# Self-attention block: the row maxima reach the scores by a VectorE addition, in place of a fourth TensorE pass, and the parts of a block change their order

## The chip, the cores and the metric

The kernel runs on one core of one Trainium2 chip. The metric is the device time of the whole program in microseconds. Five instruction streams run beside one another and meet only at semaphores: TensorE (matmuls, PE in the profile; PEld is its weight load), VectorE (DVE), ScalarE (ACT), GpSimd (POOL) and SyncE (SP), which issues the DMAs. Each stream runs in the order in which it is written.

## The reference

For each of 16 images with 512 channels and 32 x 32 = 1024 positions:

```python
h = group_norm(x, norm_w, norm_b)            # 32 groups
q, k, v = qkv_w @ h + qkv_b                  # 8 heads of 64 channels
attn = softmax(q.T @ k * 64 ** -0.5)         # 1024 x 1024 for each head
out = proj_w @ (attn @ v) + proj_b + x
```

All of it is in fp32.

## The kernel before, in words

One step `t` is a pair of heads of one image, so there are 64 steps (`T`). The first 5 and the last few are written out, the others run in a loop of 8 steps. To keep fp32 accuracy with fp16 matmuls, q, k, the normalised input, the attention output and the weights are each held as a high and a low fp16 part (`q_hi`, `q_lo`, ...), and a product is made of three passes: high x high, high x low, low x high.

The scores of a step are computed transposed, keys on the 128 partitions and 512 queries along the row, both heads beside one another: a tile `u` of 16 is 128 x 1024. `qh` is the half of the queries, `kt` the block of keys. The softmax needs, for each query, its maximum over all keys. It is found ahead of time from an approximate product of `q_hi` and `k_hi` alone (`max_tile`, line 444), 16 tiles per step, each reduced by VectorE (`reduce_max`, 831) with `negate=True`; `max_columns` (836) then takes the smaller of two halves into `neg_both`. Before the change, ScalarE scales these 128 x 8 numbers to fp16 (`max_columns`, 618), SP copies them into a row on one partition per head (`max_rows`, 308), and `scores` (455) adds them to the score in PSUM by a fourth pass, a matmul of a constant row of 64s (`m_weights`) with that row:

```python
473  mm = pe.matmul(score[u % 2][:, h, :], m_weights[r, :], m_rows[r, cols], start=False, stop=True)
```

ScalarE takes the exponential from PSUM into `prob` (8 slots, line 629), GpSimd adds up the exponentials over the keys (`add_keys`, 915), and TensorE multiplies them with v in fp32 (`values`, 476) into the bank `pv`. Scores are double buffered (`score0`, `score1`).

A step is run in 8 blocks `b`. TensorE's block (`pair`, 507) is, in this order: one maximum tile, two score tiles, one more maximum tile, a "side" product for another step (`side_product`, 430: half of q, k or v of the next step, or half of an output projection, in the order K1, V0, Q0, V1, Q1, O0, K0 of the step after the next, O1), and in even blocks four `values` tiles at the end. The bank `side` is single: before a side product `side_read` (421) waits until the one before has been read out, which for the q and k groups means the low half that VectorE makes (`side_low`, 817) from what ScalarE has made (`side_out`, 592: `k_hi`, or `q_hi` and then `q_rest`). In block 3, `max_tile` needs `q_hi` of Q0, the side product of block 2 (line 523), so TensorE waits there for ScalarE.

VectorE's block has its two `reduce_max` and, in this or that block, `max_columns`, the statistics of an image tile six steps ahead, its normalisation (`normalise`, 743) and, last, `side_low`. `group_product` and `group_spread` (376, 381) are two tiny fp32 matmuls of the group norm, once per step each. `key_totals` (489) sums the key sums over partitions at the end of block 0. SP's queue (`pair`, 344) is a strict list: load of x, column sums, inverse sums and their broadcast to `denom` (321), maxima of the second half, residual loads, maxima of the first half of the next step, stores.

Of the kernel before, what the change touches and what calls it, by code (L numbers as in the profile page):

```python
# [20 lines left out]

M_SCALE = 64.0
# [29 lines left out]
def build_attention_block(nc, x, norm_w, norm_b, qkv_w, qkv_b, proj_w, proj_b, ident_in, group_in, out):  # L52
# [28 lines left out]
    value_rows = nc.dram_tensor("value_rows", [2, C], F32, kind="Internal").ap()  # L81
    inverse_sums = nc.dram_tensor("inverse_sums", [4, HALF], F32, kind="Internal").ap()

    with ExitStack() as ctx:
# [19 lines left out]
        q_rest = [sb(f"q_rest{i}", [P, HALF]) for i in range(2)]  # L104
# [5 lines left out]
        m_rows = sb("m_rows", [P, L], F16)  # L110
        m_weights = sb("m_weights", [P, P], F16)
# [14 lines left out]
        neg_cols = [sb(f"neg_cols{i}", [P, 2, QT], F16) for i in range(2)]  # L126
        exp_bias = sb("exp_bias", [P, 1])
        bias_w = sb("bias_w", [P, RT])
# [87 lines left out]
        s_mcols = sem("s_mcols")  # L216
        s_mrows = sems("s_mrows")
# [60 lines left out]
        def _(sp):  # L278
# [29 lines left out]
            def max_rows(t, qh):  # L308

                wait_passed(s_mcols, t.at(2, qh + 3))  # L310
                cols = slice(qh * HALF, (qh + 1) * HALF)
                for h in range(2):
                    sp.dma_start(m_rows[D * h : D * h + 1, cols], neg_cols[qh][:, h, :]).then_inc(s_mrows[qh], 16)
# [23 lines left out]
            def store(o):  # L337
                for qh in range(2):
                    wait_passed(s_y, o.at(2, 2 + qh + 1))
                    sp.dma_start(out_tiles[ds(o.at(1), 1), :, qh * HALF : (qh + 1) * HALF].rearrange("a p l -> p (a l)"), y_tile[qh][:]).then_inc(s_out[qh], 16)  # L340

            max_rows(Step(None, 0), 0)

            def pair(t, par, before, qkv, ahead, norm, proj):
                if norm:
                    wait_passed(s_hlo, t.at(1, AHEAD))
                    load_x(t + AHEAD)
                if before:
                    sum_columns(t - 1)
                if before:  # L350
                    denominators(t - 1)
                max_rows(t, 1)
                if proj:
                    load_residual(t - PAIRS)
                if qkv:
                    max_rows(t + 1, 0)
                if proj:
                    store(t - PAIRS)

            def flush():  # L360
                last = Step(None, T - 1)
                sum_columns(last)
                denominators(last)
                for k in range(T - PAIRS, T):
                    load_residual(Step(None, k))
                    store(Step(None, k))
# [6 lines left out]
        def _(pe):  # L373
            pe.wait_ge(s_setup_in, 16 * 6)

            def group_product(m, n=1):

                pe.wait_ge(s_stats, m.at(1, n))
                pe.matmul(maxes[:, 1, 16 : 16 + n], group_mean[:], mean_var[:, 0:n, 0], start=True, stop=True).then_inc(s_gmean, n)

            def group_spread(m, n=1):

                pe.wait_ge(s_spread, m.at(1, n))
                pe.matmul(maxes[:, 1, 24 : 24 + n], group_mean[:], spread[:, 0:n], start=True, stop=True).then_inc(s_gvar, n)
# [70 lines left out]
            def scores(t, par, u):  # L455
# [14 lines left out]
                for h, r in enumerate(half_rows):  # L470
                    pe.matmul(score[u % 2][:, h, :], k_lo[par][r, keys], q_hi[par][r, cols], start=False, stop=False)  # L471
                for h, r in enumerate(half_rows):
                    mm = pe.matmul(score[u % 2][:, h, :], m_weights[r, :], m_rows[r, cols], start=False, stop=True)  # L473
                mm.then_inc(s_full, 1)

            def values(t, par, u):

                qh, kt = divmod(u, LT)
                if u == 0:
                    pe.wait_ge(s_vnew, t.at(2, 2))  # L480
                if kt == 0:
# [7 lines left out]
            def key_totals(t, par, maxes_before):  # L489

                pe.wait_ge(s_maxed, maxes_before)
                pe.wait_ge(s_pool, t.at(14, 21))
                for row in range(4):
                    qh, h = divmod(row, 2)
                    mm = pe.matmul(maxes[ROW * row : ROW * row + ROW, 0, :], ones[:], key_sums[par][qh][:, h, :], start=True, stop=True)  # L495
# [11 lines left out]
            def pair(t, par, before, qkv, ahead, norm, proj):  # L507
                for b in range(BLOCKS):
# [10 lines left out]
                    if measured:  # L519
                        if b == 1 and before:  # L520
                            pe.wait_ge(s_zrow, t.at(1))
                        if b == 3:
                            pe.wait_ge(s_qkhi, t.at(4, 4 + 3))
                        if b == 3 and norm:
                            pe.wait_ge(s_dve, (t + AHEAD).at(3, 1))
                        if b == 5 and norm:
                            pe.wait_ge(s_vareps, (t + AHEAD).at(1, 1))
# [4 lines left out]
                    scores(t, par, u + 1)  # L532
                    if measured:
                        max_tile(n + 1, of_max[0], of_max[1], of_max[2] + 1)
                    if side_groups(t)[b]:
# [5 lines left out]
                        side_read(*side_before(t, b))  # L541
                        side_product(target, group)
                    if norm and b in (2, 4):
                        pe.wait_ge(s_maxed, n + 2)
                        if b == 2:
                            group_product(t + AHEAD)
                        else:
                            group_spread(t + AHEAD)
                    if b == 0 and before:
                        key_totals(t - 1, 1 - par, n + 2)  # L550
                    if b % 2 == 0 and (b > 0 or before):
                        for back in (4, 3, 2, 1):
                            if b > 0:
                                values(t, par, u - back)
                            else:
                                values(t - 1, 1 - par, 2 * LT - back)

            def flush():
                last = Step(None, T - 1)
                for u in range(2 * LT - 4, 2 * LT):  # L560
# [441 lines left out]
```

## Time and profile before

| | |
|---|---|
| time, three runs | 3722.8, 3723.37, 3725.87 us; median 3723.37 us |
| the profiled execution's own time | 3724.63 us |
| its span, first to last instruction | 3722.8 us |
| busy: TensorE / GpSimd / ScalarE / VectorE | 96 / 74 / 49 / 48 % of the span |
| mean granted clock of TensorE | 0.994 |
| DMA | 39 GB/s, 12.5 % of 16 engines |

Busy time of TensorE counts the time in which at least one matmul is in flight. A matmul's duration is longer than the distance to the next one, because they are pipelined: what a matmul costs in a full stream is the distance of the starts. Two matmuls on different halves of the array run at the same time and are shown as x2.

### The profile page before, as it was taken

Reading aid. Unit: us, or ns where it says so; the run is one execution under the profiler, and the core shown is the slowest. Engines: PE = TensorE matmul, PEld = TensorE weight load, DVE = VectorE, ACT = ScalarE, POOL = GpSimd, SP = SyncE. Lnnn points to the kernel's source line nnn. Section 1 sums busy time; section 2 is a strip of 40 time slices with the busy share of each in tenths; the row PEclk is TensorE's granted clock in tenths of the full one; section 3 lists DMA queues with packets and bytes.
Section 4 is the critical chain, followed back from the end, with each engine's and each line's share of the span. In section 5 each row is a group of like instructions: output and inputs, shape, how many; then the busy total and the mean of one; then the engine's idle time right before and its main releaser. Section 6 shows DMA issues by size and latency. Waiting matters only on the chain.

```text
span 3722.8 us, 69358 instructions
## 1 busy us (share of the span) xinstructions
PE 3585.3 (96%) x25900; PEld 1580.1 (42%) x25900; DVE 1783.5 (48%) x2060; ACT 1813.7 (49%) x2193; POOL 2743.0 (74%) x1407
## 2 busy tenths in 40 slices
PE   1899999999999999999999999999999999999996
PEld 1344444444444444444444444444444444444442
DVE  7454454454444444444444444444444544444440
ACT  1354554554555455455555455455555555554442
POOL 1377777777777777777777777777777777777775
PEclk9999999999999999999999999999999999999998
DMA  2001111111111111111111111111111111111102
GB/s 92 12 18 30 35 36 47 35 38 45 35 38 44 36 38 44 36 38 45 36 38 44 35 39 44 35 38 44 37 37 44 39 35 44 41 33 32 32 27 69
DMA packets 180568, 145.86 MB, mean 39 GB/s; under 512 B 120032, under 2 KB 120288, under 8 KB 180192
## 3 DMA queue, kind: packets, MB, share of 16 engines
q1 hardware_dynamic: 180192, 140.99, 12.5%
q8 instruction: 218, 3.57, 0.4%
q14 instruction: 158, 1.29, 0.1%
HBM read 106.05 MB, written 34.08 MB: 38 GB/s over the span
## 4 chain that ended last, share of the span: by engine, by line
PE 94%; DVE 3%; POOL 1%; DMA 1%; issue 1%; SPq 0%; ACT 0%; POOLq 0%; DVEq 0%; ACTq 0%
PE pv L485 24%; PE side L404 10%; PE side L406 9%; PE side L405 9%; PE maxes L451 8%; PE score L467 6%; PE score L473 6%; PE score L471 6%; PE score L469 6%; PE side L416 3%; PE side L418 3%; PE side L417 3%; PE maxes L495 2%; DVE neg_max L834 1%; POOL key_sums_all L927 1%
## 5 line engine op out<-in xcount | busy, mean ns | idle before, releaser
L927 POOL TENSOR_TENSOR key_sums_all<-key_sums_all,prob_all 128x1024 f32<-128x1024 f32 x768 | 1825.5, 2377 | 810.2 <-ACT prob_all L629 772.7
L834 DVE TENSOR_REDUCE neg_max<-maxes 128x2 f32<-128x1024 f32 x1018 | 1247.3, 1225 | 1217.4 <-PE maxes L451 1217.3
L629 ACT ACTIVATE prob_all<-score,exp_bias 128x1024 f32<-128x1024 f32 x1024 | 1084.9, 1110 | 642.2 <-PE score L473 632.9
L485 PE MATMUL pv<-prob_all,v 128*64 128x512 f32 x4096 | 935.4, 598 | 0.0
L485 PEld LDWEIGHTS pv<-prob_all,v 128*64 128x64 f32 x4096 | 271.1, 136 | 525.9 <-issue 520.2
L451 PE MATMUL maxes<-k_hi,q_hi 64*128 64x512 f16 x2036 | 402.0, 391 | 24.7 <-DVE neg_max L834 18.6
L467 PE MATMUL score<-q_hi,k_hi 64*128 64x512 f16 x2048 | 389.8, 377 | 0.5 <-DMA m_rows<-neg_cols 0.4
L404 PE MATMUL side<-h_hi,w_hi 128*128 128x512 f16 x1016 | 388.6, 382 | 1.4 <-DVE w_lo L783 1.4
L471 PE MATMUL score<-q_hi,k_lo 64*128 64x512 f16 x2048 | 389.8, 376 | 0.0
L473 PE MATMUL score<-m_rows,m_weights 64*128 64x512 f16 x2048 | 389.8, 376 | 0.0
L469 PE MATMUL score<-q_lo,k_hi 64*128 64x512 f16 x2048 | 389.7, 376 | 0.0
L405 PE MATMUL side<-h_lo,w_hi 128*128 128x512 f16 x1016 | 385.8, 380 | 0.0
L406 PE MATMUL side<-h_hi,w_lo 128*128 128x512 f16 x1016 | 385.8, 380 | 0.0
L924 POOL TENSOR_TENSOR key_sums_all<-prob_all 128x1024 f32<-128x1024 f32 x128 | 301.9, 2359 | 75.5 <-ACT prob_all L629 75.4
L416 PE MATMUL side<-w_hi,h_hi 128*128 128x128 f16 x2032 | 348.2, 220 | 0.0
L418 PE MATMUL side<-w_hi,h_lo 128*128 128x128 f16 x2032 | 346.9, 219 | 0.0
L417 PE MATMUL side<-w_lo,h_hi 128*128 128x128 f16 x2032 | 346.9, 219 | 0.0
L451 PEld LDWEIGHTS maxes<-k_hi,q_hi 64*128 64x128 f16 x2036 | 115.5, 110 | 362.1 <-issue 259.0
L635 ACT ACTIVATE o_raw<-pv 128x512 f32<-128x512 f32 x128 | 76.4, 597 | 323.9 <-PE pv L485 323.9
L824 DVE SCALAR_TENSOR_TENSOR k_lo<-side,qk_bias,k_hi 128x512 f16<-128x512 f32 x127 | 95.4, 751 | 273.4 <-ACT k_hi L603 273.4
L416 PEld LDWEIGHTS side<-w_hi,h_hi 128*128 128x128 f16 x2032 | 198.5, 98 | 51.7 <-issue 51.4
L404 PE MATMUL side<-o_hi,w_hi 128*128 128x512 f16 x496 | 190.3, 384 | 19.0 <-POOL o_lo L944 18.9
(113 smaller groups left out, 3642.7 us busy)
## 6 DMA issues: line engine op xcount, KB each, us to landing
denom<-inverse_sums SPq DMA_DIRECT2D x256, 128.0 KB, 2.8
x_res<-in_x SPq DMA_DIRECT2D x128, 256.0 KB, 2.7
out_y<-y_tile SPq DMA_DIRECT2D x128, 256.0 KB, 2.1
x_norm<-in_x SPq DMA_DIRECT2D x58, 512.0 KB, 3.6
m_rows<-neg_cols SPq DMA_DIRECT2D x256, 1.0 KB, 2.0
z_cols<-z_rows SPq DMA_DIRECT2D x256, 2.0 KB, 2.1
prob_all<-in_L_conv_qkv_w SPq DMA_DIRECT2D x3, 1024.0 KB, 12.6
o_hi<-in_x SPq DMA_DIRECT2D x4, 512.0 KB, 5.2
```

The costliest lines, as they stand in the source:

```text
L404: pe.matmul(bank, w_hi[:, c, w0 : w0 + P], r_hi, start=(c == 0), stop=False)
L405: pe.matmul(bank, w_hi[:, c, w0 : w0 + P], r_lo, start=False, stop=False)
L406: mm = pe.matmul(bank, w_lo[:, c, w0 : w0 + P], r_hi, start=False, stop=(c == CT - 1))
L416: pe.matmul(dst, hh, wh, start=(c == 0), stop=False)
L451: mm = pe.matmul(bank[:, h, :], q_hi[par][r, qh * HALF + j : (qh + 1) * HALF : QT], k_hi[par][r, kh * HALF : (kh + 1) * HALF], start=True, ...
L467: pe.matmul(score[u % 2][:, h, :], k_hi[par][r, keys], q_hi[par][r, cols], start=True, stop=False)
L471: pe.matmul(score[u % 2][:, h, :], k_lo[par][r, keys], q_hi[par][r, cols], start=False, stop=False)
L473: mm = pe.matmul(score[u % 2][:, h, :], m_weights[r, :], m_rows[r, cols], start=False, stop=True)
L485: mm = pe.matmul(pv[D * h : D * h + D, :], v[par][:, kt, D * h : D * h + D], prob[u % SLOTS][:, h, :], start=(kt == 0), stop=(kt == LT - 1))
L629: act.activation(prob[u % SLOTS], score[u % 2][:], ACT.Exp, bias=exp_bias[:, 0:1], scale=SCALE).then_inc(s_exp, 1)
L834: dve.tensor_reduce(neg_max[qh][:, :, j, kh], bank[:], AX_X, ALU.max, negate=True).then_inc(s_maxed, 1)
L927: pool.tensor_tensor(acc, acc, prob[u % SLOTS], ALU.add).then_inc(s_pool, 1)
```

## The change

The diff, cut to what the text speaks of. `shift` holds the negated maxima of 512 queries of two heads, the same on every partition; it is made by a store of `neg_both` to DRAM and two broadcasting loads. `shifted` on VectorE adds it to the score on the way from PSUM to `prob`, and the exponential then works in place in `prob`. The group norm's per-image work moves from VectorE to ScalarE. `values` come in every block, two tiles at a time, between the scores and the second maximum tile; `side_read` stands ahead of them; `side_low` is in the block after its product, between the first `reduce_max` and the additions.

```diff
 # SP
-            def max_rows(t, qh):
-                wait_passed(s_mcols, t.at(2, qh + 3))
...
+            def spread_maxima(t, qh):
+                wait_passed(s_mboth, t.at(2, qh + 1))
+                rows_of = neg_rows[2 * qh : 2 * qh + 2, :]
+                sp.dma_start(rows_of.rearrange("h (p j) -> p h j", j=QT), neg_both[qh][:]).then_inc(s_mdram[qh], 16)
+                wait_passed(s_mdram[qh], t.at(16, 32))
                 for h in range(2):
-                    sp.dma_start(m_rows[D * h : D * h + 1, cols], neg_cols[qh][:, h, :]).then_inc(s_mrows[qh], 16)
+                    sp.dma_start(shift[qh][:, h, :], neg_rows[2 * qh + h : 2 * qh + h + 1, :].to_broadcast([P, HALF])).then_inc(s_shift[qh], 16)
 # TensorE
             def scores(t, par, u):
-                if kt == 0:
-                    pe.wait_ge(s_mrows[qh], t.at(32, 64))
-                pe.wait_ge(s_exp, t.at(2 * LT, u + 1))
+                pe.wait_ge(s_sub, t.at(2 * LT, u + 1))
...
-                for h, r in enumerate(half_rows):
-                    mm = pe.matmul(score[u % 2][:, h, :], m_weights[r, :], m_rows[r, cols], start=False, stop=True)
 # TensorE, a block
                     scores(t, par, u)
                     scores(t, par, u + 1)
+                    grouped = norm and b in (2, 4)
+                    if grouped or side_groups(t)[b]:
+                        side_read(*side_before(t, b))
+                    if grouped and b == 2:
+                        group_product(t + AHEAD)
+                    if grouped and b == 4:
+                        group_spread(t + AHEAD)
+                    if b > 0:
+                        values(t, par, u - 2)
+                        values(t, par, u - 1)
+                    elif before:
+                        values(t - 1, 1 - par, 2 * LT - 2)
+                        values(t - 1, 1 - par, 2 * LT - 1)
                     if measured:
                         max_tile(n + 1, of_max[0], of_max[1], of_max[2] + 1)
                     if side_groups(t)[b]:
...
-                        side_read(*side_before(t, b))
                         side_product(target, group)
...
-                    if b % 2 == 0 and (b > 0 or before):
-                        for back in (4, 3, 2, 1):
...
 # ScalarE
             def exponentials(t, u):
...
-                act.activation(prob[u % SLOTS], score[u % 2][:], ACT.Exp, bias=exp_bias[:, 0:1], scale=SCALE).then_inc(s_exp, 1)
+                act.wait_ge(s_sub, t.at(2 * LT, u + 3))
+                act.activation(prob[u % SLOTS], prob[u % SLOTS], ACT.Exp, bias=exp_bias[:, 0:1], scale=SCALE).then_inc(s_exp, 1)
+            def normalise(m, x_tile):
+                act.wait_ge(s_rstd, m.at(1, 1))
+                act.activation(norm_bias[:], neg_mean[:], ACT.Copy, scale=rstd[:, 0:1]).then_inc(s_nbias, 1)
+                act.wait_ge(s_nbias, m.at(1, 1 - AHEAD))
+                act.activation(x_tile, x_tile, ACT.Identity, bias=norm_bias[:, 0:1], scale=rstd[:, 0:1]).then_inc(s_xnorm, 1)
 # VectorE
+            def shifted(t, u):
+                qh, kt = divmod(u, LT)
+                if kt == 0:
+                    dve.wait_ge(s_shift[qh], t.at(32, 32))
+                dve.wait_ge(s_full, t.at(2 * LT, u + 1))
+                dve.wait_ge(s_pv, t.at(2 * LT, u + 1))
+                dve.wait_ge(s_pool, t.at(14, 7 * qh + max(kt, 1)))
+                dve.tensor_tensor(prob[u % SLOTS], score[u % 2][:], shift[qh][:], ALU.add).then_inc(s_sub, 1)
 # VectorE, a block
-                    for e in range(2):
-                        if b < 3 or qkv:
-                            reduce_max(n + e, 0 if 8 <= step < 16 else 1, step % 8 + e)
+                    if measured:
+                        reduce_max(n, qh, step % 8)
+                    if b > 0 and side_groups(t)[b - 1] and side_groups(t)[b - 1][1] < V0:
+                        side_low(*side_groups(t)[b - 1])
+                    shifted(t, 2 * b)
+                    shifted(t, 2 * b + 1)
+                    if measured:
+                        reduce_max(n + 1, qh, step % 8 + 1)
...
-                    if norm and b == 1:
+                    if norm and b == 0:
                         statistics(t + AHEAD, [x_norm[:]])
-                    if side_groups(t)[b] and side_groups(t)[b][1] < V0:
-                        side_low(*side_groups(t)[b])
```

On GpSimd `output_low` goes from block 3 to block 4 and `normed_low` to the head of block 6; ScalarE's `output` moves to blocks 0 and 4. `key_totals` writes into the `pv` bank instead of the bank of the maxima.

## Rows read from the trace of the kernel before

**Rows 1.** The page: busy us, share of the span and instructions of each engine.
```profile
PE 3585.3 (96%) x25900; PEld 1580.1 (42%) x25900; DVE 1783.5 (48%) x2060; ACT 1813.7 (49%) x2193; POOL 2743.0 (74%) x1407
```
**Rows 2.** Waits of TensorE from 600 to 3000 us: total us, times, longest.
```profile
PE maxes L451 <- issue: 3.1, 5, 0.8
```
**Rows 3.** Windows: length, busy us of PE, PEld, DVE, ACT, POOL, then clock, DMA.
```profile
1855.56:1911.12 55.56, 55.56 (x406) 24.52 (x404) 27.12 (x31) 28.16 (x34) 42.90 (x22) 1.00 0.13 39
...
3600.00:3655.00 55.00, 51.91 (x328) 18.55 (x328) 17.19 (x17) 29.99 (x35) 44.81 (x24) 1.00 0.10 30
```
**Rows 4.** Timeline of TensorE, blocks 0 to 3: start us, duration us.
```profile
1850.67 0.38 PE L406 MATMUL side<-h_hi,w_lo 128*128 128x512 f16 x1
1850.98 1.07 PE L495 MATMUL maxes<-key_sums_all,ones 128*32 128x512 f32 x8
...
1855.56 0.41 PE L451 MATMUL maxes<-k_hi,q_hi 64*128 64x512 f16 x2
1855.80 0.38 PE L467 MATMUL score<-q_hi,k_hi 64*128 64x512 f16 x2
...
1857.53 0.38 PE L451 MATMUL maxes<-k_hi,q_hi 64*128 64x512 f16 x2
...
1860.63 0.41 PE L451 MATMUL maxes<-k_hi,q_hi 64*128 64x512 f16 x2
...
1862.60 0.38 PE L451 MATMUL maxes<-k_hi,q_hi 64*128 64x512 f16 x2
1862.91 0.39 PE L404 MATMUL side<-h_hi,w_hi 128*128 128x512 f16 x1
...
1865.29 0.38 PE L406 MATMUL side<-h_hi,w_lo 128*128 128x512 f16 x1
...
1865.72 3.65 PE L485 MATMUL pv<-prob_all,v 128*64 128x512 f32 x16
1869.30 0.41 PE L451 MATMUL maxes<-k_hi,q_hi 64*128 64x512 f16 x2
```
**Rows 5.** Weight loads of the values, two neighbours.
```profile
3654.98 0.14 PEld L485 LDWEIGHTS pv<-prob_all,v 128*64 128x64 f32 x2 [0.29 <-issue]
3655.41 0.14 PEld L485 LDWEIGHTS pv<-prob_all,v 128*64 128x64 f32 x2 [0.29 <-issue]
```
**Rows 6.** Groups by line: the fourth pass, and VectorE's addition out of PSUM.
```profile
L473 PE MATMUL score<-m_rows,m_weights 64*128 64x512 f16 x2048 | 389.8, 376 | 0.0
...
L783 DVE TENSOR_TENSOR w_lo<-score,w_hi 128x512 f16<-128x512 f32 x16 | 11.0, 688 | 4.4 <-ACT w_hi L589 4.4
```
**Rows 7.** Timeline of VectorE in blocks 1 and 2.
```profile
1856.01 1.23 DVE L834 TENSOR_REDUCE neg_max<-maxes 128x2 f32<-128x1024 f32 x1 [3.45 <-PE maxes L451]
...
1867.27 0.75 DVE L828 SCALAR_TENSOR_TENSOR q_lo<-side,qk_scale,q_rest 128x512 f16<-128x512 f32 x1 [0.66 <-ACT q_rest L608]
```
**Rows 8.** Timeline of ScalarE behind the Q0 product of block 2.
```profile
1865.71 0.78 ACT L605 ACTIVATE q_hi<-side,qk_bias,qk_scale 128x512 f16<-128x512 f32 x1 [1.02 <-PE side L406]
1866.52 0.72 ACT L608 ACTIVATE q_rest<-q_hi,qk_bias 128x512 f32<-128x512 f16 x1
```
**Rows 9.** Near the start: TensorE held by a maximum's reduction.
```profile
137.62 1.22 DVE L834 TENSOR_REDUCE neg_max<-maxes 128x2 f32<-128x1024 f32 x1
...
138.90 0.41 PE L451 MATMUL maxes<-k_hi,q_hi 64*128 64x512 f16 x2 [0.63 <-DVE neg_max L834]
```
**Rows 10.** Lines 746 and 824: duration ns min/median/max, first and last start.
```profile
L746 DVE TENSOR_SCALAR x_norm<-x_norm,g_mean,rstd x58: 1860/2027/2032, 168.0 to 3333.1; 128x1024 f32<-128x1024 f32 x58
L746 DVE TENSOR_SCALAR o_hi<-o_hi,g_mean,rstd x4: 806/806/811, 48.4 to 50.6; 128x1024 f32<-128x1024 f32 x4
...
L824 DVE SCALAR_TENSOR_TENSOR k_lo<-side,qk_bias,k_hi x127: 749/751/754, 100.7 to 3575.3; 128x512 f16<-128x512 f32 x127
```
**Rows 11.** DMA issues: KB each, median us from issue to landing.
```profile
denom<-inverse_sums SPq DMA_DIRECT2D x256, 128.0 KB, 2.8
...
inverse_sums<-z_inv SPq DMA_DIRECT2D x64, 8.0 KB, 2.7
```

More of the change, by code:

```diff
@@ L20 @@
 P_SHIFT = 6.0 * float(np.log(2.0))
-M_SCALE = 64.0
 STRIDE = 8
@@ L103, in build_attention_block @@
         y_tile = [sb(f"y_tile{i}", [P, HALF]) for i in range(2)]
-        q_rest = [sb(f"q_rest{i}", [P, HALF]) for i in range(2)]
+        q_rest = sb("q_rest", [P, HALF])
         q_hi = [sb(f"q_hi{i}", [P, L], F16) for i in range(2)]
@@ L109, in build_attention_block @@
         v = [sb(f"v{i}", [P, LT, P]) for i in range(2)]
-        m_rows = sb("m_rows", [P, L], F16)
-        m_weights = sb("m_weights", [P, P], F16)
+        shift = [sb(f"shift{i}", [P, 2, HALF]) for i in range(2)]
         prob_all = sb("prob_all", [P, SLOTS, 2, HALF])
@@ L362, in flush @@
                 sum_columns(last)
+                store(last - PAIRS, 1)
                 denominators(last)
@@ L365, in flush @@
                     load_residual(Step(None, k))
-                    store(Step(None, k))
+                    for qh in range(2):
+                        store(Step(None, k), qh)
             steps(sp, pair, flush)
@@ L470, in scores @@
                 for h, r in enumerate(half_rows):
-                    pe.matmul(score[u % 2][:, h, :], k_lo[par][r, keys], q_hi[par][r, cols], start=False, stop=False)
-                for h, r in enumerate(half_rows):
-                    mm = pe.matmul(score[u % 2][:, h, :], m_weights[r, :], m_rows[r, cols], start=False, stop=True)
+                    mm = pe.matmul(score[u % 2][:, h, :], k_lo[par][r, keys], q_hi[par][r, cols], start=False, stop=True)
                 mm.then_inc(s_full, 1)
@@ L480, in values @@
                     pe.wait_ge(s_vnew, t.at(2, 2))
+                if u == 0 and (t.loop is not None or t.k > 0):
+                    pe.wait_ge(s_zrow, t.at(1))
                 if kt == 0:
@@ L494, in key_totals @@
                     qh, h = divmod(row, 2)
-                    mm = pe.matmul(maxes[ROW * row : ROW * row + ROW, 0, :], ones[:], key_sums[par][qh][:, h, :], start=True, stop=True)
+                    mm = pe.matmul(pv[ROW * row : ROW * row + ROW, :], ones[:], key_sums[par][qh][:, h, :], start=True, stop=True)
                 mm.then_inc(s_z, 1)
@@ L652, in pair @@
                     if b == 1 and before:
+                        total_rows(t - 1)
+                    if norm and b == 2:
+                        spreads(t + AHEAD)
+                    if norm and b == 4:
+                        variance(t + AHEAD)
+                    if norm and b == 6:
+                        normalise(t + AHEAD, x_norm[:])
+                        normed_high(t + AHEAD, x_norm[:])
+                    exponentials(t, 2 * b)
+                    if b == 0 and before:
                         output(t - 1, 1)
-                    if b == 5:
+                    if b == 4:
                         output(t, 0)
-                    exponentials(t, 2 * b)
                     exponentials(t, 2 * b + 1)
-                    if b == 2:
-                        max_columns(t, 1)
-                    if b == 6 and qkv:
-                        max_columns(t + 1, 0)
+                    if b == 3 and before:
+                        output_high(t - 1, 0)
+                        output_high(t - 1, 1)
                     if side_groups(t)[b]:
@@ L949, in pair @@
                         inverse_spread(t + AHEAD)
+                    if norm and b == 6:
+                        normed_low(t + AHEAD, x_norm[:])
                     if b == 0 and side_before_has_output(t):
```

158 lines of the change are left out of this document (65 added, 93 removed).

## The prediction, made before the changed kernel was run

> **What bounds the kernel now.** I read the page's busy shares first, then the waits, then the windows of one step, then the timeline of its blocks. TensorE is busy for 96 % of the span, GpSimd 74 %, the other two under half [rows 1]. Share alone says little, so the waits come next: from 600 to 3000 us TensorE waited five times, 3.1 us in all [rows 2]. One step takes 55.56 us and TensorE is busy in all of it at full clock [rows 3]. So the stream of matmuls is the time, and the change is worth what it takes out of that stream less whatever gaps it puts in.
>
> What a matmul costs is the distance of starts [rows 4]. From the first score matmul of a block at 1855.80 to its second maximum at 1857.53 there are eight pairs: 0.216 us a pair. Changes of kind cost more: maximum to side product 0.31 (1862.60 to 1862.91), side product to an fp32 matmul 0.31 (1850.67 to 1850.98), that is 0.094 over the plain 0.216. A group of four values takes 3.58 to the next maximum; at 0.43 a pair of weight loads [rows 5] eight are 3.44, so 0.14 is the way out of fp32. From the first maximum of a block to its first score is 0.24.
>
> **The matmuls.** The fourth pass has 2048 matmuls [rows 6], 16 pairs a step: 16 x 0.216 = 3.46 us leave each step. The values now come in every block. Before, an even block had two changes at 0.094 and one way out at 0.14, an odd one two at 0.094. Now each block has three (scores to values, maximum to side, side to maximum) and one way out: 0.094 more in an even block, 0.234 in an odd one, 4 x 0.328 = 1.31 a step. Net, if TensorE never waited: -2.15 us a step, 63 steps, -135 us. The group norm's two products and the key totals are only moved.
>
> **The wait for the low half, four times a step.** Take an odd block and count from the start of its first maximum. The side product just ended was a K or Q half. TensorE issues the maximum, six score pairs, and could start the values at 0.24 + 5 x 0.216 + 0.31 = 1.63 us. Now `side_read` stands there and waits for `side_low`, which on VectorE stands behind this same block's first `reduce_max`. That reduction starts 0.45 us after its maximum (1855.56 to 1856.01) and takes 1.23 [rows 4, 7]: 1.68. The operands are there by then: for Q0 the last matmul starts at 1865.29 with 0.38, ScalarE's two instructions run to 1867.24 [rows 4, 8], and the next maximum would have started 0.31 after that last matmul, so q_rest is ready at 1.64 on the block's clock; for a K half it is one instruction and earlier. Then `side_low`, 0.75 [rows 7]: 2.45. TensorE starts 0.06 after what it waited for (137.62 + 1.22 to 138.90 [rows 9]): 2.51. The gap is 2.51 - 1.63 = 0.88 us. K1, Q0, Q1 and K0 are made in blocks 0, 2, 4 and 6, so blocks 1, 3, 5 and 7 have it: 3.52 a step. Before, `side_read` stood after the second maximum and the four values at the end of the even block covered all of this. After a V or O half it is one ScalarE instruction, ready before 1.63: no gap. Behind the waiting `side_read` stand the values, the second maximum, the side product, and the next block.
>
> **The wait for q_hi, once a step.** Block 3's first maximum needs `q_hi` of Q0, the last product of block 2. Until now the values, 3.58 us, stood between; now nothing does. ScalarE ends q_hi at 1866.49, 1.20 after the start of the last Q0 matmul at 1865.29 [rows 4, 8]; with 0.06 to wake TensorE and the 0.31 that it needs anyway, the gap is 1.20 + 0.06 - 0.31 = 0.95 us. The low-half wait comes on top of it, since it hangs on this maximum's reduction.
>
> **The addition on VectorE.** 16 a step, 128x1024 out of PSUM with one operand in SBUF. The trace has no such instruction at this size. From below the reduction of the same size out of PSUM, 1.23 [rows 7]; a 512-wide addition takes 0.688 [rows 6], twice that is 1.38; from above twice the 512-wide low half, 2 x 0.75 = 1.50. I take 1.23, the row of the same size. An odd block of VectorE is then 0.45 + 1.23 + 0.75 + 2 x 1.23 + 1.23 = 6.12 (6.66 at 1.50), and TensorE's odd block 2.51 + 4 x 0.43 + 0.14 + 0.31 + 12 x 0.216 + 0.094 = 7.37. So it is hidden, also at its upper bound; VectorE loses the 2.03 us normalisation besides. The exponentials of an odd block follow its additions and end near 6.1; they are used in the next block at 1.63. An even block is 6.5 and easier. ScalarE, busy 28.2 us of a step [rows 3], takes over the normalisation (some 2 us, as it costs VectorE) ahead of block 6's exponentials, and in blocks 2 and 4 a few short instructions that wait for TensorE's group products at about 1.9; the first addition of these blocks ends at 2.9, so the exponentials behind them lose little, and again have until the next block.
>
> The nearest thing against that is contention with GpSimd: the normalisation, all in SBUF, takes 2.03 us in the steady state but 0.81 in the setup, while the k_lo instruction, PSUM and SBUF, takes 749 to 754 ns in every place of the run [rows 10]. The addition has the operands of the latter, so I charge nothing. The Trainium skill (SBUF — State Buffer, section Who interferes with whom) says that a VectorE instruction with at most one SBUF input, outside the two-port modes, does not contend with GpSimd: by it the addition falls with k_lo and the sum stands, by the normalisation's row it would be the rival at 4256 below.
>
> **The maxima's way.** The store and the broadcasts replace two small DMAs. `max_columns` ends near 5.6 in block 2; a store like that of the inverse sums lands 2.7 us later, a broadcast 2.8 [rows 11]; with 0.4 to 0.9 for each issue that is about 12.5, some 5.8 into block 3 (block 2 is 6.7 long). The first addition that needs it is at 1.7 in block 4, and block 3 is 7.37 + 0.95 long: over 4 us to spare; at double landing times it would come about 1 us late. SP's wait for the store holds behind it only the residual loads and stores, needed later. GpSimd's 42.9 us a step [rows 3] fit. The start and the last step change by a few us either way; I take zero.
>
> **Sum.** A full step: -2.15 + 3.52 + 0.95 = +2.32 us. Steps 4 to 62 have all of it: 59 x 2.32 = 137. Steps 0 to 3 have no projections, so blocks 5 and 7 don't wait: 4 x (-2.15 + 1.76 + 0.95) = 2. Together +139 us on the profiled execution's own 3724.6: 3864. The median of the runs shown is 1.3 us lower: 3863.
>
> **Rivals.**
> Faster: the waits are hidden. It is one mechanism, `side_low` done before TensorE asks. It decides at a low-half gap of (2.15 - 0.95) / 4 = 0.30 us: below that the change gains. Without any low-half gap: 63 x (-2.15 + 0.95) = -76, 3648; with q_hi hidden as well 3589. For it speaks only that VectorE is idle half the time; against it that the reduction cannot start before the block's own maximum, and 1.23 + 0.75 follow it in program order.
> Only one wait: q_hi is hidden, the low half stands: 59 x 1.37 - 4 x 0.39 = +79, 3803. Against it, nothing stands between Q0 and block 3's maximum.
> VectorE becomes the bound: if each addition is held by GpSimd as the normalisation is, +1.22, a step of VectorE is 16 x 1.23 + 16 x 2.45 + 4 x 0.75 + 2.2 = 64.0, +8.4 a step: +532, 4256. Other new waits (broadcasts late by 1 us in both halves: +126) lie between.
> TensorE's clock falls in the gaps: in the last steps it was busy 51.91 of 55 us and the clock was 1.00 [rows 3]; here it would be busy about 92 %. I give it next to nothing.
>
> **Chances.** Forecast 0.66, own range 3825 to 3920 (0.15 us of error in each gap, 0.3 in the changes of kind). One wait only 0.07. VectorE, broadcasts or another new wait, above 3920, 0.14. Waits hidden, faster, 0.10. Gains and waits that cancel to within 0.2 %, about what a measurement here can tell from no change, 0.03. So faster 0.10, same 0.03, slower 0.87. The range 3800 to 3950 takes in the case of one wait and the nearer part of the new waits.
>
> **What would show it.** Right: TensorE's rows show a gap before the values in odd blocks, released by VectorE's low half, about 0.9 us, some 250 times; one before a maximum released by q_hi, about 0.95 us, 63 times; the step about 57.9 us; VectorE near 80 % busy and its idle time ended by TensorE. Wrong: no idle time of TensorE in odd blocks (then 3589 to 3648); additions near 2.4 us or a wait of VectorE for `shift` (then far slower); a granted clock below 1 in the steady part.

## The result and the profile after

| | before | after |
|---|---|---|
| median, range | 3723.36 us (3722.80 to 3725.87, 4 runs) | 3905.83 us (3903.42 to 3908.09, 4 runs) |
| profiled execution | 3724.63 us | 3907.09 us |
| ratio of the times | | 1.0489, 95 % interval 1.0470 to 1.0507 |

The kernel is 4.9 % slower. The forecast was 3863 us with a range of 3800 to 3950: right in sign and kind, 43 us too low.

The page of the changed kernel, busy us and share by engine, answers to [rows 1]:

```profile
PE 3519.3 (90%) x23852; PEld 1454.4 (37%) x23852; DVE 2775.3 (71%) x2791; ACT 1987.9 (51%) x2413; POOL 2733.3 (70%) x1407
```

TensorE has 2048 matmuls less (1024 pairs) and fell from 96 % to 90 % busy: it works less and waits more. Its waits from 600 to 3000 us (total, times, longest) answer to [rows 2]:

```profile
PE pv L490 <- DVE k_lo L830: 62.1, 82, 1.0
PE pv L490 <- DVE q_lo L834: 59.7, 82, 0.8
PE maxes L458 <- ACT q_hi L607: 38.7, 41, 0.9
PE maxes L458 <- issue: 5.7, 5, 1.4
```

Where five short waits of 3.1 us in all stood, there are now two families: 164 waits before a value product (L490) for the low half of a K or Q, four in each of 41 steps, and 41 before a maximum for `q_hi`, one a step. One step and the stretch by windows (length, busy PE, PEld, DVE, ACT, POOL, clock, DMA share) answer to [rows 3]:

```profile
2007.02:2065.25 58.23, 54.45 (x373) 22.42 (x373) 42.42 (x43) 31.09 (x38) 42.72 (x23) 1.00 0.20 56
600.00:3000.00 2400.00, 2233.75 (x15257) 924.14 (x15256) 1737.65 (x1724) 1275.12 (x1561) 1751.68 (x903) 1.00 0.20 56
```

The step grew from 55.56 to 58.23 us (58.41 in most others), with the clock at 1.00 all through. The timeline of TensorE in blocks 1 and 3 of this step (start, duration) answers to [rows 4]:

```profile
2008.02 0.41 PE L458 MATMUL maxes<-k_hi,q_hi 64*128 64x512 f16 x2
2008.26 0.38 PE L472 MATMUL score<-q_hi,k_hi 64*128 64x512 f16 x2
...
2009.34 0.38 PE L476 MATMUL score<-q_hi,k_lo 64*128 64x512 f16 x2
2010.41 1.94 PE L490 MATMUL pv<-prob_all,v 128*64 128x512 f32 x8 [0.69 <-DVE k_lo L830]
2012.28 0.41 PE L458 MATMUL maxes<-k_hi,q_hi 64*128 64x512 f16 x2
2012.62 0.23 PE L423 MATMUL side<-w_hi,h_hi 128*128 128x128 f16 x1
...
2021.94 0.38 PE L413 MATMUL side<-h_hi,w_lo 128*128 128x512 f16 x1
2023.27 0.41 PE L458 MATMUL maxes<-k_hi,q_hi 64*128 64x512 f16 x2 [0.95 <-ACT q_hi L607]
```

Beside it what each wait hangs on: VectorE in block 1 (answers to [rows 7]), ScalarE and the two DMAs of the maxima in blocks 2 and 3 (answer to [rows 8]):

```profile
2008.47 1.23 DVE L840 TENSOR_REDUCE neg_max<-maxes 128x2 f32<-128x1024 f32 x1 [1.25 <-PE maxes L458]
2009.61 0.74 DVE L830 SCALAR_TENSOR_TENSOR k_lo<-side,qk_bias,k_hi 128x512 f16<-128x512 f32 x1
2010.27 2.35 DVE L856 TENSOR_TENSOR prob_all<-score,shift 128x1024 f32<-128x1024 f32 x2
...
2021.19 0.37 SPq L314 DMA_DIRECT2D neg_rows<-neg_both  x1
2022.36 0.78 ACT L607 ACTIVATE q_hi<-side,qk_bias,qk_scale 128x512 f16<-128x512 f32 x1 [1.84 <-PE side L413]
2022.84 0.81 SPq L317 DMA_DIRECT2D shift<-neg_rows  x2
```

The chain of the low half is in these rows: maximum at 2008.02, reduction from 2008.47, `k_lo` from 2009.61 to 2010.35, values at 2010.41, 0.06 later. The new addition is in the groups by line and at its own line (minimum, median, maximum in ns), and the broadcast in the DMA issues (KB, median us to landing; they answer to [rows 11]):

```profile
L856 DVE TENSOR_TENSOR prob_all<-score,shift 128x1024 f32<-128x1024 f32 x1024 | 1201.6, 1215 | 14.5 <-DMA shift<-neg_rows 8.7 <-PE score L476 5.4
```
```profile
L856 DVE TENSOR_TENSOR prob_all<-score,shift x1024: 1211/1215/1226, 133.8 to 3843.1; 128x1024 f32<-128x1024 f32 x171
```
```profile
shift<-neg_rows SPq DMA_DIRECT2D x256, 256.0 KB, 4.2
```

### Where the 182.5 us went

Counted between the starts of the key totals of successive steps, in the two profiled executions (3907.09 - 3724.63 = 182.5):

| stretch | before | after | change |
|---|---|---|---|
| start to the first key totals | 186.31 | 195.65 | +9.3 |
| steps 1 to 3 | 161.8 | 173.5 | +11.7 |
| steps 4 to 60 (57) | 3171.0 | 3329.7 | +158.7, 2.78 a step |
| the rest | | | +2.7 |

### The profile page after: what moved, and what is told of

Read it like the earlier page. It is cut to its first block, busy times and chain, and to the rows that moved or that the text cites. A ratio compares the mean times of both kernels' runs of the same rounds, so it can differ in the third digit from the quotient of the medians.

```text
span 3905.3 us, 66323 instructions
## 1 busy us (share of the span) xinstructions
PE 3519.3 (90%) x23852; PEld 1454.4 (37%) x23852; DVE 2775.3 (71%) x2791; ACT 1987.9 (51%) x2413; POOL 2733.3 (70%) x1407
## 4 chain that ended last, share of the span: by engine, by line
PE 80%; DVE 9%; issue 5%; ACT 3%; POOL 2%; DMA 1%; DVEq 0%; SPq 0%; POOLq 0%
PE pv L490 24%; PE side L411 9%; PE maxes L458 8%; PE side L413 8%; PE side L412 8%; PE score L476 4%; PE score L474 4%; PE score L472 4%; PE side L423 3%; PE side L425 3%; PE side L424 3%; DVE k_lo L830 2%; DVE q_lo L834 2%; DVE neg_max L840 2%; ACT q_hi L607 2%
## 5 line engine op out<-in xcount | busy, mean ns | idle before, releaser
L840 DVE TENSOR_REDUCE neg_max<-maxes 128x2 f32<-128x1024 f32 x1018 | 1248.1, 1226 | 995.1 <-PE maxes L458 969.9
L623 ACT ACTIVATE prob_all<-prob_all,exp_bias 128x1024 f32<-128x1024 f32 x1024 | 1162.8, 1147 | 875.0 <-DVE prob_all L856 871.9
L856 DVE TENSOR_TENSOR prob_all<-score,shift 128x1024 f32<-128x1024 f32 x1024 | 1201.6, 1215 | 14.5 <-DMA shift<-neg_rows 8.7
L490 PE MATMUL pv<-prob_all,v 128*64 128x512 f32 x4096 | 996.2, 607 | 179.5 <-DVE k_lo L830 90.9
L490 PEld LDWEIGHTS pv<-prob_all,v 128*64 128x64 f32 x4096 | 252.6, 136 | 661.7 <-issue 409.1
L458 PE MATMUL maxes<-k_hi,q_hi 64*128 64x512 f16 x2036 | 415.8, 405 | 90.0 <-ACT q_hi L607 58.4
L619 ACT ACTIVATE y_tile<-side,bias,row_scale 128x512 f32<-128x512 f32 x124 | 96.4, 777 | 212.2 <-PE side L413 204.3
L607 ACT ACTIVATE q_hi<-side,qk_bias,qk_scale 128x512 f16<-128x512 f32 x127 | 98.7, 777 | 202.2 <-PE side L413 202.2
```

The costliest lines, as they stand in the source:

```text
L458: mm = pe.matmul(bank[:, h, :], q_hi[par][r, qh * HALF + j : (qh + 1) * HALF : QT], k_hi[par][r, kh * HALF : (kh + 1) * HALF], start=True, ...
L490: mm = pe.matmul(pv[D * h : D * h + D, :], v[par][:, kt, D * h : D * h + D], prob[u % SLOTS][:, h, :], start=(kt == 0), stop=(kt == LT - 1))
L623: act.activation(prob[u % SLOTS], prob[u % SLOTS], ACT.Exp, bias=exp_bias[:, 0:1], scale=SCALE).then_inc(s_exp, 1)
L840: dve.tensor_reduce(neg_max[qh][:, :, j, kh], bank[:], AX_X, ALU.max, negate=True).then_inc(s_maxed, 1)
L856: dve.tensor_tensor(prob[u % SLOTS], score[u % 2][:], shift[qh][:], ALU.add).then_inc(s_sub, 1)
```

## The experiments

Every kernel was timed against the kernel before on the same chip; ratios are to that. Between the sessions the median of the kernel before moved from 3723.4 to 3725.0 us, so a difference between two changed kernels can be off by some 2 us, beside the spread given with each. Three theories were on the table: the waits on TensorE's stream cost the time (mine); the addition, or its traffic, costs it; the changes of kind in TensorE's new order cost it.

### One wait taken away: the low half

`side_read` goes behind the second maximum, as it stood before the change:

```diff
-                    if grouped or side_groups(t)[b]:
+                    if grouped:
                         side_read(*side_before(t, b))
...
                     if side_groups(t)[b]:
                         target, group = side_groups(t)[b]
+                        if not grouped:
+                            side_read(*side_before(t, b))
```

> The changed kernel with one wait moved: in the blocks without a group product TensorE reads out the side bank after the second maximum, not ahead of the values. Theory (the place of this wait costs four gaps a step): the gaps of about 0.75 us before the values in odd blocks go, 4 x 0.75 x 60 = 180 us: 3725 (3700 to 3750). Rival (the addition on VectorE is the real limit and the wait only shows it): the idle time turns up before the second maximum, the side product or the next block's maximum, and the time stays above 3870.

Measured: 3711.14 us (3709.67 to 3711.61), ratio 0.9963 (0.9949 to 0.9977): 194.7 us less than the changed kernel. TensorE's waits from 600 to 3000 us:

```profile
PE maxes L458 <- ACT q_hi L609: 40.6, 43, 0.9
PE maxes L458 <- issue: 9.3, 5, 2.4
```

The family of the low half is gone and the other one is untouched. One wait's place in the order was worth more than the whole loss of the change.

### The other wait taken away: q_hi

The Q0 product goes to block 1 and V0 to block 2, so that a whole block lies between Q0 and the maximum that needs it:

```diff
-            return [(t + 1, K1) if qkv else None, (t + 1, V0) if qkv else None,
-                    (t + 1, Q0) if qkv else None, (t + 1, V1) if qkv else None,
+            return [(t + 1, K1) if qkv else None, (t + 1, Q0) if qkv else None,
+                    (t + 1, V0) if qkv else None, (t + 1, V1) if qkv else None,
```

> The changed kernel with two side products exchanged: Q0 in block 1 and V0 in block 2, so that block 3's first maximum finds q_hi done. Theory (this wait is a gap of its own, once a step): TensorE's wait for q_hi, 0.93 us x 63, goes and the four low-half gaps stay: 3905 - 60 = 3845 (3835 to 3860). Rival (it only hides a wait for something else in block 3): 3895 to 3910.

Measured: 3853.31 us (3851.70 to 3854.75), ratio 1.0345 (1.0328 to 1.0362), 52.5 us less than the changed kernel. The waits on `q_hi` are gone; the low half keeps four a step, one of them now ahead of the group norm's product (L386):

```profile
PE pv L490 <- DVE k_lo L830: 62.2, 82, 1.0
PE side L386 <- DVE q_lo L834: 39.0, 42, 0.9
PE pv L490 <- DVE q_lo L834: 32.5, 42, 0.8
```

### Both taken away

Both edits together, with the group norm's first product moved from block 2 to block 3:

```diff
-                    grouped = norm and b in (2, 4)
+                    grouped = norm and b in (3, 4)
```

> The two repairs together: the read-out of the side bank after the second maximum as in e1_read_late, Q0 in block 1 and V0 in block 2 as in e2_q0_early, and for that the first group product in block 3. Theory (two independent gaps): 3711 - 63 x 0.95 = 3651 (3640 to 3670), TensorE without waits in the steady part, a step 55.57 - 3.46 plus the changes of kind. Rival (the q_hi gap gives VectorE or ScalarE time that they need; without it another wait appears): 3690 or more.

Measured: 3652.58 us (3649.60 to 3654.45), ratio 0.9805 (0.9787 to 0.9822). It beats the kernel before by 2 % and the changed one by 253 us; the two edits alone gave 194.7 + 52.5 = 247. Its waits, and one step by windows:

```profile
PE maxes L458 <- issue: 9.8, 5, 2.4
```
```profile
2039.18:2093.29 54.11, 54.11 (x373) 22.43 (x372) 42.08 (x43) 31.19 (x38) 42.78 (x23) 1.00 0.19 60
```

This is the changed order with nothing waiting, and so the place to read what its changes of kind cost: 54.11 - 55.57 + 3.46 = 2.00 us a step, not the 1.31 of the prediction. The third theory is thus true for 2.00 us a step, which is less than the pass gives back: without the waits the change is a gain.

### The low half from VectorE's side

`side_low` goes ahead of the block's first reduction on VectorE; TensorE's order stays as changed:

```diff
+                    if b > 0 and side_groups(t)[b - 1] and side_groups(t)[b - 1][1] < V0:
+                        side_low(*side_groups(t)[b - 1])
                     if measured:
                         reduce_max(n, qh, step % 8)
-                    if b > 0 and side_groups(t)[b - 1] and side_groups(t)[b - 1][1] < V0:
-                        side_low(*side_groups(t)[b - 1])
```

> The changed kernel with one exchange on VectorE: the low half stands ahead of the block's first reduction. Theory (the gap is the reduction plus the low half, in program order): in blocks 1 and 7 the k low half ends at about 1.6 and the gap goes, in block 3 too, since the late maximum gives q_rest time; in block 5 q_rest ends at 1.64 and the gap stays: 3 x 0.75 x 60 = 135: 3770 (3750 to 3800). Rival (ScalarE's high half and rest, or the wake-up, set the gap): within 10 us of 3906.

Measured: 3775.96 us (3774.62 to 3777.46), ratio 1.0137 (1.0119 to 1.0156), 130 us less than the changed kernel. Waits:

```profile
PE maxes L458 <- ACT q_hi L607: 40.6, 43, 0.9
PE pv L490 <- DVE q_lo L834: 33.3, 43, 0.8
```

The 82 waits on `k_lo` are gone and half of those on `q_lo`. So it was the reduction standing ahead of `side_low` that held the K halves. In block 5 (Q1) the operand itself is late: by the prediction's own clock `q_rest` comes at 1.64, `side_low` ends at 1.64 + 0.75, and the wait is 1.64 + 0.75 + 0.06 - 1.63 = 0.82 us; the distance of the starts gives 0.84. Block 3 (Q0) shows none because its maximum is held 0.94 us by `q_hi` already.

### The fourth pass put back in the changed order

A fourth pass of the same size, of the two low halves, joins the scores; addition and order stay:

```diff
-                    mm = pe.matmul(score[u % 2][:, h, :], k_lo[par][r, keys], q_hi[par][r, cols], start=False, stop=True)
+                    pe.matmul(score[u % 2][:, h, :], k_lo[par][r, keys], q_hi[par][r, cols], start=False, stop=False)
+                for h, r in enumerate(half_rows):
+                    mm = pe.matmul(score[u % 2][:, h, :], k_lo[par][r, keys], q_lo[par][r, cols], start=False, stop=True)
```

> The changed kernel with a fourth pass put back on TensorE (low half of k by low half of q, 16 pairs a step), the addition on VectorE kept. Theory (the low-half gaps are ended by VectorE at a fixed distance from the block's first maximum, so matmuls ahead of the wait run inside the gap): each odd block gives back 0.43 us of its 0.76, a step costs 16 x 0.216 - 4 x 0.43 = 1.73 us more, 63 x 1.73 = 109: 4015 (4000 to 4030). Rival (the stream of matmuls alone sets the time): 3.46 x 63 = 218 more: 4123 (4105 to 4140).

Measured: 4003.81 us (4002.93 to 4004.10), ratio 1.0748 (1.0730 to 1.0766), 98 us more than the changed kernel, against 3.46 x 63 = 218 for the matmuls alone. The waits for the low half shrink, by as much as the scores grow under them:

```profile
PE maxes L458 <- ACT q_hi L609: 37.8, 40, 0.9
PE pv L492 <- DVE k_lo L832: 26.0, 79, 0.5
PE pv L492 <- DVE q_lo L836: 23.7, 80, 0.3
```

So more than half of what the removed pass gave was handed straight to the wait for the low half.

### The addition in the old order

The kernel before, with the addition for the fourth pass and the group norm's arithmetic on ScalarE, but TensorE's old order (values four at a time, in even blocks) and the old order of SP's queue. On VectorE:

```diff
                     if measured:
                         reduce_max(n, qh, step % 8)
+                    shifted(t, 2 * b)
                     if measured:
                         reduce_max(n + 1, qh, step % 8 + 1)
...
+                    shifted(t, 2 * b + 1)
```

> The kernel before with the fourth pass replaced by the addition on VectorE, with the maxima spread by DMA and the group norm's work on ScalarE as in the changed kernel, but TensorE's blocks in the old order (maximum, scores, maximum, side product, four values in even blocks). Theory (the order costs, not the addition): no gaps, 55.57 - 3.46 = 52.1 us a step, 3724 - 63 x 3.46 = 3506 (3500 to 3560). Rival (the addition costs: VectorE's longer block, the exponential from SBUF, the broadcasts): 3720 or more.

Measured: 3835.89 us (3827.82 to 3847.17), ratio 1.0295 (1.0270 to 1.0321). A plain miss by 330 us, which looked like the rival, an addition that costs. The waits (600 to 3000 us) and the rows around one of them say otherwise:

```profile
PE maxes L455 <- DVE neg_max L842: 97.8, 41, 4.4
```
```profile
2023.27 11.19 SPq L344 DMA_DIRECT2D out_y<-y_tile  x2
2034.80 0.35 SPq L308 DMA_DIRECT2D x_norm<-in_x  x1
...
2038.59 1.29 DVE L724 BATCH_NORM_STATS2 stats<-x_norm 128x6 f32<-128x512 f32 x2 [2.84 <-DMA x_norm<-in_x]
2040.15 1.21 DVE L842 TENSOR_REDUCE neg_max<-maxes 128x2 f32<-128x1024 f32 x1
2041.42 0.41 PE L455 MATMUL maxes<-k_hi,q_hi 64*128 64x512 f16 x2 [2.03 <-DVE neg_max L842]
```
```profile
2041.90:2045.40 3.50, 3.50 (x36) 3.50 (x35) 3.02 (x4) 1.76 (x2) 1.56 (x1) 0.51 0.03 7
```

Read upwards: the maximum waits for a reduction, this stands behind the statistics of the next input tile, these wait for its load, and the load stands in SP's queue behind the two stores of an output tile, whose row is 11.19 us long. I had moved the statistics to the place that they have in the changed kernel but not the stores. The third fence is the window behind the gap: TensorE busy all through, at a granted clock of 0.51, its lower level of 1.2 GHz.

### The same with the stores in the changed order

```diff
                 if norm:
                     load_x(t + AHEAD)
+                if side_before_has_output(t):
+                    store(t - 1 - PAIRS, 1)
...
                 if proj:
-                    store(t - PAIRS)
+                    store(t - PAIRS, 0)
```

> e4_add_old_order with SP's queue as in the changed kernel: the second store of a step goes behind the next step's load of x. Theory (the old order needs it: x waited behind a store, VectorE's statistics came late, TensorE stood 2.03 us in block 1 and ran the next stretch at the lower clock): block 1 falls from 8.49 to about 4.8 us, 63 x 3.6 = 227: 3610 (3590 to 3640); what is left above 3506 is 0.2 us in each block, in which the second maximum waits for the first one's reduction, now that a pair less stands between them. Rival (the addition makes VectorE late in the old order in any case): 3800 or more.

Measured: 3662.79 us (3659.13 to 3663.25), ratio 0.9832 (0.9814 to 0.9849). The queue was the cause of most of the miss: 173 us came back by moving one store. But 3610 was expected, a miss of 53 us. TensorE in one odd block, and VectorE beside it:

```profile
2006.08 0.41 PE L458 MATMUL maxes<-k_hi,q_hi 64*128 64x512 f16 x2
...
2007.41 0.38 PE L476 MATMUL score<-q_hi,k_lo 64*128 64x512 f16 x2
2007.82 0.41 PE L458 MATMUL maxes<-k_hi,q_hi 64*128 64x512 f16 x2
2008.16 0.23 PE L423 MATMUL side<-w_hi,h_hi 128*128 128x128 f16 x1
```
```profile
2006.53 1.23 DVE L845 TENSOR_REDUCE neg_max<-maxes 128x2 f32<-128x1024 f32 x1
2007.67 1.22 DVE L861 TENSOR_TENSOR prob_all<-score,shift 128x1024 f32<-128x1024 f32 x1
```

The second maximum starts 0.41 us after the last score pair, not 0.22, in all eight blocks of a step. It needs the maxima's buffer, which the first one's reduction holds until 2006.53 + 1.23 = 2007.76, and starts 0.06 later. With four passes this return took less time than the scores; with three it is the longer, and takes back 8 x 0.19 = 1.5 us a step. The list of waits does not have it; only the distance of the starts does. This return was in the expectation already and does not explain the 53 us; the next experiment shows another 0.67 us a step (42 us in 63 steps) that was not, and the rest is in the start and the first steps.

### The pass put back where nothing else changes

To test that reading, and to price the pass by itself, the fourth pass of above was put into the last kernel and into the one with both waits away. Both have the same edit:

```diff
+                for h, r in enumerate(half_rows):
+                    mm = pe.matmul(score[u % 2][:, h, :], k_lo[par][r, keys], q_lo[par][r, cols], start=False, stop=True)
```

> The kernel of e7_old_order_stores with a fourth TensorE pass in every score block again (k_lo x q_lo, 16 pairs a step, added to the scores as a fourth partial product). In that order the second maximum starts 1.74 us after the first, because it waits for the first one's reduction (0.45 + 1.23 + 0.06), while three passes would allow 0.24 + 6 x 0.216 = 1.54. Theory: this wait already takes 0.2 of the 0.43 us that the pass saves a block, so putting the pass back costs 8 x (1.97 - 1.74) = 1.9 us a step, 63 steps: +119, 3782 us (3765 to 3800), and the distance from the last score pair to the second maximum falls from 0.41 to 0.22. Rival: the 0.41 is a price of the change of kind itself; then the pass costs 16 x 0.216 = 3.46 a step, +218, 3880 us or more, and the 0.41 stays.

Measured: 3733.63 us (3731.54 to 3736.46), ratio 1.0024 (1.0014 to 1.0033): 70.8 us more than without the pass, far below the rival's 218, and less than my 119. The 0.41 fell back to 0.22 in all eight blocks (1.73 us a step in place of 3.28), which is the theory's point. The same place of an odd block as above:

```profile
2031.74 0.38 PE L478 MATMUL score<-q_lo,k_lo 64*128 64x512 f16 x2
2031.96 0.38 PE L458 MATMUL maxes<-k_hi,q_hi 64*128 64x512 f16 x2
2032.27 0.23 PE L423 MATMUL side<-w_hi,h_hi 128*128 128x128 f16 x1
```

What I had not priced: the maximum before a side product ran again 0.38 us long, not 0.41, and the product started 0.31 behind it, not 0.34; and two side products a step, 0.56 behind their maximum in the kernel with three passes, were back at 0.31 too (for one of them the list of waits names ScalarE's read of the product before). Together these distances are 2.49 us a step in place of 3.16. So of 3.46 us, 1.55 were lost to the reduction's return and 0.67 to what follows the second maximum, and the pass was worth 1.26 a step.

> The kernel of e5_no_gaps with the same fourth pass (k_lo x q_lo) put back. In that order nothing waits, and the second maximum has the values ahead of it, so the pass should cost its whole 3.46 us a step: +218, 3870 us (3860 to 3885). Rival: some of it lies under a wait that the profile does not name in this order too, as in e3_fourth_back, where it cost only 98 us; then 3750 to 3820.

Measured: 3850.61 us (3848.15 to 3851.05), ratio 1.0336 (1.0319 to 1.0354), 198 us more than without the pass. One step of each kernel with the pass, the old order first:

```profile
2025.41:2080.98 55.57, 55.57 (x406) 24.48 (x405) 42.01 (x43) 30.33 (x38) 42.82 (x23) 1.00 0.19 58
```
```profile
2030.86:2088.42 57.56, 57.56 (x406) 23.97 (x405) 42.13 (x43) 31.07 (x38) 42.74 (x23) 1.00 0.19 56
```

57.56 - 54.11 = 3.45: here the pass costs its sixteen pairs and nothing hides it. The total is 9 us below the expected range; the steps near the start have less to lose (55.28 in place of 54.30 us in step 1). The first fence is worth a second look: 55.57 us is the step of the kernel before, to the hundredth. Addition, broadcasts and the group norm on ScalarE, all there, cost TensorE nothing in a steady step. The 9 us by which this kernel is slower than the one before lie mostly ahead of the first key totals (193.41 in place of 186.31 us).

## Why the prediction was right, and where its sizes were off

One steady step of the changed kernel (58.23 us) beside the same order without waits (54.11) and the kernel before (55.57), summed from the distances of the starts; the pass is priced by the two kernels without waits (57.56 and 54.11):

| term, us a step | predicted | measured |
|---|---|---|
| fourth pass away | -3.46 | -3.45 |
| changes of kind | +1.31 | +2.00 |
| wait for the low half | 4 x 0.88 = +3.52 | 0.75 + 0.76 + 0.76 + 0.85 = +3.12 |
| wait for q_hi | +0.95 | +1.02 |
| sum | +2.32 | +2.69; by the steps 58.23 - 55.57 = +2.66 (2.78 in the mean of 57 steps) |

**The changes of kind: the mis-sized term.** The prediction counted three changes in every block and priced each from one distance of [rows 4]. Changes and ways out of fp32 that it counted came to 1.4, near the forecast. Two things were left out. The maximum that follows the values starts with a change itself; it runs 0.41 us, and the side product follows 0.34 us behind it, not 0.31: 2.72 in place of 2.49 us a step, some 0.2. It could have been read: in [rows 4] the maximum behind the values is 0.41 long and its first score 0.24 behind, where the one behind scores is 0.38 long; the 0.31 was taken from the second kind and used for the first. (The change of kind is not needed for it: in the old order with three passes the maximum follows scores, held by a reduction, and has the same 0.41 and 0.34. What makes them longer is not shown.) And the group norm's two fp32 products, called "only moved", lost cheap neighbours: side product to group product 0.21 and on to the values 0.21 before, scores to group product 0.31 and on 0.31 after, +0.40 in all. An instruction that is moved takes the prices of its new neighbours.

Each change costs 0.09 to 0.12 us over the plain distance of 0.216, and the way out of the fp32 values 0.15. The Trainium skill (TensorEngine Tiling (Array Packing), section Key Properties) says that a change of tiling mode drains TensorE; these distances, 0.31 in place of 0.216, agree.

**The low half: the mechanism right, 0.12 us too long.** Place, releaser and count (four a step) are as forecast, and the edits on either engine bear it out: TensorE's took all four waits away, VectorE's three. The sum added full durations on VectorE, 1.23 and 0.75, and has a slip in it: 1.68 + 0.75 is 2.43, not 2.45. In the rows the next instruction starts 0.09 before the last one's row ends (2008.47 + 1.23 = 2009.70, `k_lo` at 2009.61), so the values start 2.39 after the maximum, not 2.51, and the gap is 0.76. The longest, 0.85, is in block 5, where Q1's `q_rest` and not the reduction comes last: ScalarE ends it at 2038.42 + 0.72 = 2039.14, and `q_lo` starts at 2039.17. In most other steps block 1 is longer still: there the values start 0.24 after `k_lo` ends, not 0.06, which is the whole difference between 58.41 and 58.23 us. What holds them for the 0.18 the rows do not name.

**q_hi: right.** 0.93 a time in the list of waits (58.4 us in 63, the whole run), 1.02 from the distances, 0.95 forecast; TensorE started 0.13 us after ScalarE's end (2022.36 + 0.78 to 2023.27), where the 0.06 was read behind VectorE. Taking it away gave 52.5 us, 0.83 a step: less than 1.02, because the low-half wait behind Q0 is 1.00 there and not 0.76 (the distance from the last score to the group product is 1.31, 0.31 without a wait).

**The addition: right.** 1.215 us against 1.23, hidden, from 1211 to 1226 ns in all 1024. VectorE is busy 42.42 of the 58.23 us, 73 %, where near 80 was forecast. Contention with GpSimd did not come, though GpSimd is busy 42.72 us of the step. The Trainium skill (SBUF — State Buffer, section Who interferes with whom) says that a VectorE instruction with at most one SBUF input, outside the two-port modes, does not contend with GpSimd; the trace agrees, with 1226 ns as the longest. The rival at 4256 us rested on an operation with both sides in SBUF [rows 10] and failed as that one does not stand for the other.

**The maxima's way: right in the steady part.** The broadcast lands in 4.2 us, not 2.8, and VectorE still waits for it only twice (8.7 us above): 3.2 us in the first step and 5.5 in the last. The prediction took zero for start and tail; they are +9.3 and +2.7. The wait in the first step is not the reason for the +9.3, since TensorE had waited there 3.0 us for the copied maxima before; step 0 has the same long gaps as the three steps after it.

**Steps 1 to 3: missed, +11.7 in place of 3 x 0.56 = +1.7.** They have no output projections, so blocks 5 and 7 have no side product, and TensorE waits there for VectorE's reductions. The waits from 195 to 370 us, and the window of the three steps:

```profile
PE maxes L458 <- DVE neg_max L840: 11.5, 6, 2.0
PE maxes L458 <- ACT q_hi L607: 2.6, 3, 0.9
PE pv L490 <- DVE q_lo L834: 2.1, 3, 0.7
PE pv L490 <- DVE k_lo L830: 2.1, 3, 0.7
```
```profile
195.65:369.20 173.55, 155.31 (x1046) 62.57 (x1045) 126.97 (x127) 89.45 (x108) 120.57 (x61) 0.95 0.15 38
```

In the kernel before, TensorE waited nine times for reductions in these steps, 10.3 us, 1.3 at most, with the clock at 1.00. Here the waits are 18.3 us, 8.0 more. And the clock is 0.95 in the mean: behind five of the six gaps of 1.9 to 2.0 us it fell to 0.50, for 17 us in all with TensorE busy throughout, which by an estimate (half of it) cost 8.5. With 3 x -3.46 for the pass and about 3 x 2.00 for the changes of kind that gives 12, against the 11.7. The prediction had asked what the gaps of a steady step would do to the clock, and there they did nothing; the longer gaps of these steps it did not have.

The 43 us of error, then: 9.3 - 0.6 = 9 up to the first key totals, 10 in steps 1 to 3, 158.7 - 57 x 2.32 = 26 in steps 4 to 60, and 2.7 - 2 x 2.32 = -2 behind them. In the steady steps +0.69 for the changes of kind and -0.40 for the low half partly cancelled, which is luck; the 0.18 of block 1 makes most of what the mean has over the step shown. The rival "waits hidden" (3589 to 3648) did not happen in the changed kernel, and its numbers fail for the kernels that do hide them: 3648 stood for one without the low half's wait, which measured 3711.14, and 3589 for one without either, which measured 3652.58. Both are some 63 us over, by the same mis-sized term (0.69 x 63 = 43) and, for most of the rest, by the start and the steps 1 to 3.

## What to carry to other kernels

Price a removed instruction by what returns under it, not by its length: the same sixteen matmul pairs were worth 3.45, about 1.6 (98 / 63) and 1.26 us a step in three orders, because a wait that a reduction sets was standing beneath them in two. When an engine's order is rewritten, list for every wait in it the instruction that releases it and where that one stands in its own engine's (or queue's) order; here moving one wait by a few lines gave 195 us, and moving one store 173. And read the price of a change of kind from a row with the same neighbour on both sides.

## What the hardware showed that was not expected

In the old order with the late load, a gap of 2.03 us on TensorE was followed by matmuls at half rate (starts 0.107 us apart for 128 columns, not 0.056; granted clock 0.51 from 2041.90 to 2045.40), which cost some 1.7 us more, half of that stretch; behind the gaps of 0.7 to 1.0 us of the changed kernel, five in a steady step, the clock stayed at 1.00, and so it did behind those of 1.3 us in steps 1 to 3 of the kernel before. And some DMAs that the change did not touch took longer to land: the residual loads 4.5 us in place of 2.7, the input tile 5.1 in place of 3.6. The stores (2.1 and 2.0) and the broadcasts of the inverse sums (2.8 and 2.9) did not; that the new broadcasts' traffic is the cause was not tested.
